# The slots' low part in two halves inside the base systems, and their scale row in a PSUM bank

## The edit

The row `gxs`, by which the slots are scaled, lies in the first 256 columns of PSUM bank 2 instead of in SBUF; it is written in step -3 and read in step -2. The subtraction `slots_low` takes a range of slots. Its first half runs in step 1, behind the fourth pair of the base system, and its second half at the same place of step 12 (`NCH - 4`); the whole ran in step 1 behind the first doubling.

```diff
--- before.py
+++ after.py
@@ -193,7 +193,6 @@
         neg_half_s = sb("neg_half_s", [P, NS])
         gx = sb("gx", [P, D])
         gs = sb("gs", [P, D])
-        gxs = sb("gxs", [P, D])
         gx_col = sb("gx_col", [P, KD])
         w1_in = room[:, 0].rearrange("p (k n) -> p k n", k=KD)
 
@@ -202,6 +201,7 @@
         w2_in = seT[:, :, :, :].rearrange("p s k n -> p (s k n)").bitcast(F32).rearrange("p (f n) -> p f n", f=NF)
         bank = [ctx.enter_context(nc.psum_tensor(f"a_bank{n}", [P, 512], F32)) for n in range(8)]
         by_batch = [k[:, :].rearrange("p (b t) -> p b t", b=B) for k in bank]
+        gxs = bank[2][:, 0:D]
 
         def side(ap, l, right):
 
@@ -731,9 +731,12 @@
                 if past == NS:
                     last.then_inc(slots_ok, 1)
 
-            def slots_low():
+            def slots_low(first, past):
                 dve.wait_ge(slots_ok, 2)
-                dve.tensor_tensor(sp_l[:, :, :], slots_g[:, :, :], sp_h[:, :, :], ALU.subtract).then_inc(slots_ok, 1)
+                last = dve.tensor_tensor(sp_l[:, first:past, :], slots_g[:, first:past, :], sp_h[:, first:past, :],
+                                         ALU.subtract)
+                if past == NS:
+                    last.then_inc(slots_ok, 1)
 
             def prepare():
                 dve.wait_ge(consts_in, N_CONSTS)
@@ -761,6 +764,11 @@
                         product(i + 2, s)
                     if live(i + 2):
                         column(i + 2, s)
+                    if s == 3:
+                        if at == 1:
+                            slots_low(0, NS // 2)
+                        if at == NCH - 4:
+                            slots_low(NS // 2, NS)
                     if s == 4:
                         if live(i + 3) and at != -2:
                             biases(i + 3, r, 3)
@@ -824,8 +832,6 @@
                     slots_scaled(NS // 2, NS)
                 if at == -1:
                     mixture_weights(5)
-                if at == 1:
-                    slots_low()
                 if at == NCH - 1:
                     for t in range(2, 6):
                         early_maxima(t)
```

## What the kernel has to compute

```python
def attn(x):                      # x already layer-normed
    q, k, v = x @ Wq + bq, x @ Wk + bk, x @ Wv + bv
    k = k / max(norm(k), 1e-12)
    alpha, beta, gate = sigmoid(x @ Wa + ba), sigmoid(x @ Wb + bb), sigmoid(x @ Wg + bg)
    for t in time:                # S is 128 x 128 for each batch
        S = S @ (alpha_t * (I - beta_t * k_t k_t^T)) + beta_t * v_t k_t^T
        o_t = (q_t @ S) * gate_t
    return o @ Wo + bo

def ffn(x):
    xn, se = rms_norm(x, gamma_x), rms_norm(slot_embeds, gamma_slot)
    logits = einsum('bsd,etd->bset', xn, se)
    slots = einsum('bsd,bset->betd', xn, softmax(logits, axis=1))
    processed = gelu(slots @ w1) @ w2
    return einsum('bnd,bsn->bsd', processed, softmax(logits over all slots))

x = x + attn(layernorm(x))
out = x + ffn(layernorm(x))
```

## Where the time went without the edit

| | |
|---|---|
| median of 3 runs | 1182.07 us |
| profiled execution, its own time | 1181.81 us |
| its span in the profile | 1180.2 us |
| TensorE matmul busy | 1117.5 us (95%) |
| VectorE busy | 944.2 us (80%) |
| ScalarE busy | 736.9 us (62%) |
| GpSimd busy | 322.9 us (27%) |
| mean granted TensorE clock | 0.978 |

### Profiler output for the unedited kernel

One profiled execution on the slowest core, in us unless ns is written; L12 is line 12 of the kernel. 1 busy time (PEld: TensorE's weight loads), 2 busy tenths in 40 slices (PEclk: granted clock), 3 DMA queues, 4 the chain that ended last, 5 costly groups with the idle time before them and its releaser, 6 DMA issues.

```text
span 1180.2 us, 26880 instructions
## 1 busy us (share of the span) xinstructions
PE 1117.5 (95%) x8600; PEld 860.1 (73%) x8600; DVE 944.2 (80%) x2193; ACT 736.9 (62%) x1386; POOL 322.9 (27%) x391
## 2 busy tenths in 40 slices
PE   4599899999999979999999999999999999999998
PEld 2487788888888765487786486787486787487787
DVE  5888888888888856998586998576998666998665
ACT  4446556666676545597663697674597764497763
POOL 3847555667556621000022000022000022000022
PEclk9699999999999988999999999999999999999999
DMA  6113322333323252331274031364030355000165
GB/s 198 49 45 99 117 78 83 89 89 114 109 80 89 82 129 67 99 73 45 63 157 95 2 72 36 72 137 114 2 72 27 72 129 129 1 2 1 19 125 126
DMA packets 185512, 93.97 MB, mean 80 GB/s; under 512 B 123680, under 2 KB 176928, under 8 KB 185440
## 3 DMA queue, kind: packets, MB, share of 16 engines
q1 hardware_dynamic: 178384, 75.40, 26.9%
q0 software_dynamic: 5792, 17.05, 5.0%
q10 hardware_dynamic: 1264, 0.53, 0.2%
HBM read 38.42 MB, written 29.36 MB: 57 GB/s over the span
## 4 chain that ended last, share of the span: by engine, by line
PE 71%; DVE 13%; issue 7%; ACT 3%; POOL 0%; DMA 0%; DVEq 0%; ACTq 0%; SPq 0%; POOLq 0%
PE m_wide L2047 14%; PE m_wide L1927 11%; PE m_wide L2021 7%; PE m_wide L2007 7%; PE a_bank L1118 4%; DVE m_Dm L1627 3%; PE a_bank L1130 3%; DVE m_El L1635 2%; PE m_wide L2032 2%; ACT m_Eh L1810 2%; PE a_bank L1180 2%; PE a_bank L1256 2%; PE a_bank L1169 2%; PE m_wide L1981 2%; PE a_bank L1220 1%
## 5 line engine op out<-in xcount | busy, mean ns | idle before, releaser
L1565 POOL DMA_DIRECT2D out_dram<-m_o x64 | 35.4, 553 | 620.9 <-DVE m_o L1749 508.9
L1981 PE MATMUL m_wide<-m_X,m_Eh 128*128 128x257 f16 (+1 forms) x1024 | 171.0, 273 | 2.1 <-DVE m_El L1635 1.6
L1927 PE MATMUL m_wide<-seT,XT 128*128 128x512 f16 x672 | 147.7, 380 | 1.0 <-issue 1.0
L2047 PE MATMUL m_wide<-m_Ph,m_Th 128*128 128x257 f16 x512 | 140.5, 274 | 0.0
L1981 PE MATMUL m_wide<-m_X,m_El 128*128 128x257 f16 (+1 forms) x512 | 139.8, 273 | 0.0
L2047 PE MATMUL m_wide<-m_Ph,m_Tl 128*128 128x257 f16 x512 | 139.5, 273 | 0.0
L2047 PE MATMUL m_wide<-m_Pl,m_Th 128*128 128x257 f16 x512 | 139.2, 272 | 0.0
L1927 PEld LDWEIGHTS m_wide<-seT,XT 128*128 (+1 forms) x672 | 65.7, 98 | 78.9 <-issue 2.0
L1981 PEld LDWEIGHTS m_wide<-m_X,m_Eh 128*128 128x128 f16 x1024 | 99.3, 98 | 18.9 <-issue 3.1
L1783 ACT COPY L<-m_wide 128x512 f32<-128x512 f32 (+1 forms) x112 | 65.1, 584 | 74.6 <-PE m_wide L1927 73.8
L1803 ACT ACTIVATE m_E<-m_Dm,m_eshift 128x512 f32<-128x512 f32 x128 | 92.5, 722 | 21.1 <-DVE m_Dm L1627 20.6
(11 more groups left out here) (199 smaller groups left out, 2739.9 us busy)
## 6 DMA issues: line engine op xcount, KB each, us to landing
L<-in_L_attn_x_dram SPq DMA_DIRECT2D x16, 512.0 KB, 6.8
Mrep<-M_dram SPq DMA_DIRECT2D x32, 256.0 KB
x_dram<-x SPq DMA_DIRECT2D x16, 512.0 KB, 6.3
m_X<-X_dram SPq DMA_DIRECT2D x128, 64.0 KB, 1.8
m_x1t<-x_dram POOLq DMA_DIRECT2D x32, 256.0 KB, 3.6
out_dram<-m_o POOLq DMA_DIRECT2D x64, 128.0 KB, 2.4
M_dram<-M_ SPq DMA_DIRECT2D x16, 256.0 KB, 2.6
X_dram<-Xh SPq DMA_DIRECT2D x16, 256.0 KB, 2.3
```

Source lines behind the costliest of these rows:

```text
L1927: last = pe.matmul(lg[t % 4], XT[:, sx * KD + k, bass.ds((4 * g + t) * P, P)], seT[:, ss, k, z * HS:(z + 1) * HS], start=(c == 0), stop=(c ...
L1981: last = pe.matmul(acc[v][q], e[t % 4][:, qs], X[:, sx, bass.ds(4 * g + t, 1), 0:XW].rearrange("q a n -> q (a n)"), start=first and e is E ...
L2047: last = pe.matmul(co[p], a, pp[:, e, 0:XW], start=(c == 0), stop=(c == 3 * NS - 1))
```

## Forecast, written ahead of the run

In the two attention steps touched, VectorE and TensorE were taken to set the end in turns, with nothing later absorbing the gain. -1.6 - 1.5 - 4.3 + 1.0 = -6.4 us, from 1182.07 to 1175.7 us, range 1172.0 to 1180.5.

## Timing with the edit

The kernel now needs 0.7% less time.

The kernel after takes 1172.61 us, the median of 4 runs (1172.06 to 1175.0), against 1181.49 us before in the same comparison. The ratio is 0.993 with a 95% interval of 0.9913 to 0.9947, so it is faster by 6 to 10 us. The profiled execution is the slowest of the four, with 1175.0 us; the other three took 1172.06 to 1172.93 us.

The account below looks back on a forecast made before the run.

Parts of the forecast that it names:

- the scale row in PSUM: Step -2: most of the eight VectorE slot scalings near their best time, about 5 us less VectorE work, 1.6 us won.
- a shorter wait of TensorE in step 1: Step 1: TensorE's 3.08 us wait for VectorE before the transposes shrinks by 1.2 to 2 us, taken as 1.5.
- TensorE's clock behind this wait: Step 1, behind the wait: full clock in place of 0.50 and 0.57 would take 4.9 us less, taken as 4.3.
- the second half: Step of chunk 12, where TensorE is the limit with little slack: 1.0 us charged of the half's 1.2 us.
- The direction: Whole kernel: faster by over 0.2% with chance 0.80, within 0.2% 0.14, slower 0.06.
- The forecast's way to a slower kernel: Clock still falls in step 1 and once more in step 12, for another 4.3 us: about 1184.3 us; slower had chance 0.06.

## Review

### Why the kernel became faster, and where the prediction was off

The kernel became faster by 0.7% (ratio 0.993, 0.9913 to 0.9947; 1172.61 us). The forecast was 1175.7 us, with a range of 1172.0 to 1180.5 us. It was added up from four terms: 1.6 us won by the scale row in PSUM, 1.5 us by a shorter wait of TensorE in step 1, 4.3 us by TensorE's clock behind this wait, and 1.0 us lost in step 12 to the second half. That is 6.4 us, beside 8.3 us by the measured ratio. The direction, the clock and the second half held. The scale row was put too low, and the shorter wait was reached by two misses that partly cancel.

**The main cause is TensorE's clock in step 1.** Before, VectorE subtracted the slots' low part (2.44 us) behind the first doubling of step 1, the first of the operations that join the solved blocks. TensorE then stood idle for 3.08 us, and behind that the granted clock was 0.50 over 5.0 us and 0.57 over the next 5.5 us, nearly all of it at the 1.2 GHz level. In the kernel after, one half of the subtraction runs earlier in step 1, in the base system (the short products and subtractions at the start of a step), and the other in step 12. TensorE's matmuls are idle for 0.06 us at the old place, the clock is 1.00, and steps 1 and 2 together are 6.2 us shorter (49.48 against 55.71 us). With VectorE's work of before and TensorE's wait filled by 24 matmuls whose results nobody reads, the clock stayed at 1.00 and the two steps took 51.59 us: 4.1 of the 6.2 us are the clock, and the kernel with that filler alone measured 0.9965 (0.9951 to 0.9979) of before. The forecast had taken 4.3 us. The Trainium skill, page "TensorE: Matmul & The Clock Gate", section "HAM oscillation — how this bites in real kernels", tells this pattern for a kernel that waits for transfers: each wait lets the clock gate fall, and the next stretch of matmuls starts cold. The trace agrees with the pattern, here for a wait for VectorE, by the 0.50 behind the 3.08 us wait and the 1.00 once it is filled.

**The other 2.1 us of step 1 are VectorE's shorter chain.** From the first doubling to the second VectorE needs 4.36 us (135.71 to 140.07) in place of 7.38 (135.18 to 142.56), 3.0 us less. The first half costs 0.9 us of it back: from the last doubling of the step before to the first doubling of step 1 VectorE needs 16.55 us in place of 15.64, and the matmuls of the queries on TensorE wait 0.51 us for it. The forecast let the wait shrink by 1.2 to 2 us and took 1.5. That was too little, as the whole 2.44 us left this place, and the low part of X behind it became 0.85 us shorter. It also charged nothing for the first half in the base system. That 1.5 us lies near the measured 2.1 us is in part luck. So is the clock that stayed up: it was expected with about 1 us of waiting left (the 1.5 us taken would leave 1.6), and such a wait did let it fall elsewhere (with the halves alone and the scale row in SBUF, behind 1.13 us in step -2, the one that scales the slots); what was left here was 0.06 us.

**The place decides, and halving adds nothing.** With the first half left at its old place and the second in step 12, the wait was still 2.02 us, the clock fell again, and steps 1 and 2 were 53.57 us long: 2.1 us less than before, but 4.1 us more than in the kernel after. With the whole part in the base system they were 50.53 us, and the kernel took 0.9929 (0.9911 to 0.9947) of before, as fast as with halves. Behind the first doubling GpSimd is at work: its product of 512 columns took 3.31 us beside the whole low part and 2.26 us in the kernel after, against 1.25 us alone, and the low part of X was 2.28 us in place of 1.43. In the base system GpSimd is idle (from 120.60 to 127.20 us in the kernel after, around the first half at 121.36). At the old place the subtraction started a run of delays, in which VectorE and GpSimd held each other up in turn.

**The term that was mis-sized: the scale row.** The forecast counted 1.6 us, because TensorE at half clock seemed to leave only 0.6 us at one point and 1 us behind it. The row is the operand by which VectorE scales the slots. With it in PSUM and nothing else changed the kernel measured 0.9973 (0.9964 to 0.9983) of before: 3.2 us, and at least 2.0. Both waits of TensorE were there to be won: before, its transposes waited 0.62 us behind the first doubling and 1.07 us behind the second, and in the kernel after neither wait is left. What was missing: the length of the half clock in this step (step -2) was taken as given. The window over 60 to 66 us before, with the granted clock at 0.67, where it is 0.70 in the kernel after:

```profile
60.00:66.00 6.00, 5.46 (x32) 5.12 (x31) 6.00 (x8) 1.84 (x4) 4.92 (x4) 0.67 0.49 140
```

Worked out from these, TensorE reached full clock 14.0 us into the step before and 11.8 us into it after, and its transposes of the state took 0.61 us in place of 1.04. The same in windows of half a microsecond: in the four profiles with the row in PSUM full clock came back 10.5 to 12.3 us into the step and stayed; in the four with the row in SBUF it came back 13.2 to 18.9 us into the step, and in one of them it fell once more for 3.5 us. That the clock comes back earlier because TensorE waits less is the likely reading; no run tried it by itself. And the one profile of the kernel before that the forecast used was a favourable sample of this step: over four profiles each, it took 20.77 us with the row in SBUF and 17.57 us with it in PSUM, against 19.83 and 17.66 us in the first two.

The reason for the faster scalings was right. With both inputs in SBUF five of the eight scalings took 1.48 to 1.74 us, all while GpSimd worked. The three that started in the gap of GpSimd from 58.29 to 60.49 us took 0.45 to 0.48 us, what they take from PSUM, as this line of the kernel before, cut to 59.0 to 59.4 us, shows for one of them, with the two GpSimd rows around the gap:

```profile
L729 DVE SCALAR_TENSOR_TENSOR L<-XT,srn,gxs x1: 475/475/475, 58.9 to 58.9; 128x256 f32<-128x256 f32 x1
```

```profile
56.85 1.44 POOL L450 TENSOR_TENSOR L<-M_,a_const 128x512 f32<-128x512 f32 x1
60.49 1.36 POOL L438 TENSOR_TENSOR kTg_<-kT,gbc_ 128x512 f32<-128x512 f32 x1 [2.20 <-DVE gbc_ L586]
```

So PSUM is not faster in itself here (475 ns from SBUF, 472 ns from PSUM); it takes the operation out of GpSimd's way. The Trainium skill, page "SBUF — State Buffer", section "Who interferes with whom", says that a VectorE instruction with two SBUF inputs contends with a GpSimd instruction that reads SBUF, and one with at most one SBUF input does not. The trace agrees: 1476 ns against 472 ns at the median.

**The second half in step 12** was charged with 1.0 us. Step 12 took 24.43 to 24.87 us in the three kernels that have it there, and 23.51 to 23.86 us in the five that don't: 0.9 us.

The pieces add up to 3.2 + 6.2 - 0.9 = 8.5 us, beside the measured 6 to 10 us. The forecast's way to a slower kernel, a clock that still falls in step 1 and once more in step 12, did not come about: the clock stayed at 1.00 in step 1.

What stays open: steps 13 and 14, up to the first maximum, took 32.58 to 36.27 us over the eight profiles, without a relation to the change that could be seen. In all eight the clock is at half for some microseconds around its start. In seven it falls a second time, between 437 and 453 us, and in the one with the first half at its old place, the shortest, it does not. Two windows before, and the same two of the kernel with the first half at its old place:

```profile
440.00:445.00 5.00, 3.27 (x28) 2.67 (x26) 0.45 (x2) 2.13 (x5) 1.38 (x3) 0.79 0.01 3
445.00:450.00 5.00, 5.00 (x18) 3.08 (x17) 0.49 (x1) 2.71 (x6) 0.00 (x0) 0.53 0.00 0
```

```profile
440.00:445.00 5.00, 4.32 (x29) 3.01 (x29) 0.69 (x1) 2.77 (x6) 0.00 (x0) 1.00 0.00 0
445.00:450.00 5.00, 5.00 (x33) 3.51 (x31) 3.60 (x6) 3.08 (x6) 0.00 (x0) 1.00 0.13 38
```

Why the clock stayed up in the one and not in the other stays open.

### What to carry to other kernels

Where one engine makes TensorE wait for a few microseconds, price the half clock behind the wait as well as the wait; here it was twice as much as the shorter wait brought in the end (4.1 against 2.1 us), and matmuls that compute nothing, put into the wait, show on the chip how much it is. Long work of VectorE with two SBUF inputs was best placed here where GpSimd is idle, and for short operations it paid to put one of the inputs into a free PSUM bank. One profile of a step in which the clock changes between its two levels can be 1 to 2 us off (19.83 to 21.37 us over four profiles with the row in SBUF); a forecast from it should carry that width.

### What the runs showed of the hardware that was not expected

The length of the wait alone does not tell whether the clock falls. In the kernel before it fell within the 3.08 us wait, 0.5 us before TensorE started again. With the first half at its old place it fell behind a wait of 2.02 us, about 0.9 us after TensorE had started again. With the halves alone it fell behind a wait of 1.13 us in step -2, where it stayed up behind 1.07 us in the kernel before, and with the whole part in the base system it stayed up behind 1.58 us.

A filler of 24 fp16 matmuls of 256 columns, 2.78 us in all, held the clock at 1.00 although TensorE still waited 0.47 us behind it.

A VectorE subtraction can hold GpSimd up by most of its own length: GpSimd's 512-column product took 3.31 us beside the 2.44 us low part, against 1.25 us alone, 2.06 us more. The product had started 0.26 us behind the subtraction, so by this it stood still nearly until the subtraction ended.
